# Lane marks made block by block in two fixed buffers, and zero stores spread over the tiles of counts

## The edit

The lane marks are written by one VectorE operation of 125 columns for each block, straight from the record's column, into a buffer with two places. They stand between the two parts of the source marks, and the first part signals through the lane mark that follows it. The cast of the lanes to 16 bits is gone, and so is the wait for the lane marks at the head of each pair of blocks. The records are loaded by one transfer and not by two. Of the 19 stores of zeros, up to two are issued behind the store of each finished tile, where all were issued before the first tile.

```diff
--- before.py
+++ after.py
@@ -460,55 +460,50 @@
 
         def count_matrix(Asb, edge_pairs):
 
-            B = 16
             recs = sb("recs", [S, SC, RW], F32, c)
-            w = sb("w", [S, SC, P], F16, c)
-            lane16 = sb("lane16", [S, SC], F16, c)
+            w = sb("w", [S, 2, P], F16, c)
             hot = sb("hot", [S, 2, N], F16, c)
             iota16 = sb("iota16", [S, N], F16, c)
             zero = sb("zero", [S, 512], F16, c)
             blank = sb("blank", [128, 2, D], F32, c)
+            blank_made, blank_put = sem("blank_made"), sem("blank_put")
             C0 = COLS[0][1]
-            ld, zeroed, ranked, copied, w_made, stored = (sem(n) for n in ("recs_loaded", "zeroed", "iota_copied", "lanes_copied", "lane_marks_made", "A_stored"))
-            hot_made = [sem(f"source_marks_made{j}") for j in range(2)]
-            used = [[sem(f"source_marks_used{j}{h}") for h in range(2)] for j in range(2)]
+            ld, zeroed, w_made, hot_made, stored = (sem(n) for n in ("recs_loaded", "zeroed", "first_columns_made", "last_columns_made", "A_stored"))
+            first_used = [sem(f"first_columns_used{h}") for h in range(2)]
+            used = [sem(f"marks_used{h}") for h in range(2)]
             tile_done, tile_kept = sem("tile_done"), sem("tile_kept")
-            blank_made, blank_put = sem("blank_made"), sem("blank_put")
             with nc.Block() as block:
                 @block.sync
                 def _(sp):
-                    for rows_ in (slice(0, 64), slice(64, S)):
-                        sp.dma_start(recs[rows_], table.rearrange("(p c) w -> p c w", p=S)[rows_]).then_inc(ld, 16)
+                    sp.dma_start(recs[:], table.rearrange("(p c) w -> p c w", p=S)).then_inc(ld, 16)
                     sp.wait_ge(blank_made, 1)
                     blanks = [x_slots.rearrange("(n u p) d -> n p u d", u=2, p=128)[n] for n in range(SLOT_TILES // 2)]
                     blanks += [y_slots.rearrange("(n u p) d -> n p u d", u=2, p=128)[n] for n in range(2 * N // 256, SLOT_TILES // 2)]
-                    for n, rows_ in enumerate(blanks):
-                        sp.dma_start(rows_, blank[:]).then_inc(blank_put, 16)
                     for t in range(T):
                         sp.wait_ge(tile_kept, t + 1)
                         sp.dma_start(A_dram[:, t, :], Asb[:, t, :]).then_inc(stored, 16)
+                        for rows_ in blanks[2 * t:2 * t + 2]:
+                            sp.dma_start(rows_, blank[:]).then_inc(blank_put, 16)
                     sp.wait_ge(blank_put, 16 * len(blanks))
                     sp.wait_ge(stored, 16 * T)
-
 
                 @block.vector
                 def _(dve):
                     nc.vector.memset(zero[:], 0.0).then_inc(zeroed, 1)
+                    nc.vector.tensor_copy(iota16[:], iota[:]).then_inc(zeroed, 1)
                     nc.vector.memset(blank[:], 0.0).then_inc(blank_made, 1)
-                    nc.vector.tensor_copy(iota16[:], iota[:]).then_inc(ranked, 1)
-                    dve.wait_ge(ranked, 1)
-                    dve.wait_ge(ld, 32)
-                    nc.vector.tensor_copy(lane16[:], recs[:, :, 0:1].rearrange("p c a -> p (c a)")).then_inc(copied, 1)
-                    dve.wait_ge(copied, 1)
+                    dve.wait_ge(zeroed, 2)
+                    dve.wait_ge(ld, 16)
                     for n in range(SC):
                         h = n % 2
-                        if n % B == 0:
-                            nc.vector.tensor_tensor(w[:, n:n + B], iota16[:, 0:P].unsqueeze(1).to_broadcast([S, B, P]),
-                                                    lane16[:, n:n + B].unsqueeze(2).to_broadcast([S, B, P]), ALU.is_equal).then_inc(w_made, B // 2)
-                        for j, (c0, c1) in enumerate(((0, C0), (C0, N))):
-                            if n >= 2:
-                                dve.wait_ge(used[j][h], n // 2)
-                            nc.vector.tensor_scalar(hot[:, h, c0:c1], iota16[:, c0:c1], recs[:, n, 1:2], None, ALU.is_equal).then_inc(hot_made[j], 1)
+                        dst = recs[:, n, 1:2]
+                        if n >= 2:
+                            dve.wait_ge(first_used[h], n // 2)
+                        nc.vector.tensor_scalar(hot[:, h, 0:C0], iota16[:, 0:C0], dst, None, ALU.is_equal)
+                        if n >= 2:
+                            dve.wait_ge(used[h], n // 2)
+                        nc.vector.tensor_scalar(w[:, h], iota16[:, 0:P], recs[:, n, 0:1], None, ALU.is_equal).then_inc(w_made, 1)
+                        nc.vector.tensor_scalar(hot[:, h, C0:N], iota16[:, C0:N], dst, None, ALU.is_equal).then_inc(hot_made, 1)
 
                 @block.tensor
                 def _(pe):
@@ -519,15 +514,14 @@
                         for j, (c0, cn) in enumerate(COLS):
                             nc.tensor.matmul(bank[0:P, 3 * (t % 2) + j, 0:cn], zero[:, 0:P], zero[:, 0:cn], start=True, stop=False, skip_group_check=True)
                         with pe.Fori(edge_pairs[t], edge_pairs[t + 1]) as n:
-                            pe.wait_ge(w_made, n + 1)
                             for h in range(2):
                                 for j, (c0, cn) in enumerate(COLS):
                                     if j < 2:
-                                        pe.wait_ge(hot_made[j], n * 2 + (h + 1))
-                                    last = nc.tensor.matmul(bank[0:P, 3 * (t % 2) + j, 0:cn], w[:, bass.ds(n * 2 + h, 1), :].rearrange("p a n -> p (a n)"),
-                                                            hot[:, h, c0:c0 + cn], start=False, stop=False, skip_group_check=True)
-                                    if j != 1:
-                                        last.then_inc(used[min(j, 1)][h], 1)
+                                        pe.wait_ge((w_made, hot_made)[j], n * 2 + (h + 1))
+                                    last = nc.tensor.matmul(bank[0:P, 3 * (t % 2) + j, 0:cn], w[:, h], hot[:, h, c0:c0 + cn], start=False, stop=False, skip_group_check=True)
+                                    if j == 0:
+                                        last.then_inc(first_used[h], 1)
+                                last.then_inc(used[h], 1)
 
                         nc.tensor.matmul(bank[0:P, 7, 0:2], zero[:, 0:P], zero[:, 0:2], start=True, stop=True).then_inc(tile_done, 1)
```

## The program it belongs to

```python
def _gcn_conv(x, W, b, src, dst, n):
    h = x @ W
    loop = jnp.arange(n, dtype=src.dtype)
    src2 = jnp.concatenate([src, loop])
    dst2 = jnp.concatenate([dst, loop])
    deg = jax.ops.segment_sum(jnp.ones_like(dst2, dtype=h.dtype), dst2, num_segments=n)
    dinv = jnp.where(deg > 0, jax.lax.rsqrt(deg), 0.0)
    norm = dinv[src2] * dinv[dst2]
    msgs = h[src2] * norm[:, None]
    out = jax.ops.segment_sum(msgs, dst2, num_segments=n)
    return out + b
...
neigh = jax.ops.segment_sum(feature[src], dst, num_segments=n)      # third graph layer
...
agg = jax.ops.segment_sum(x[s], d, num_segments=n)                  # fourth graph layer
```

## Where the time went without the edit

| what | before |
|---|---|
| median of three executions | 2588.02 us (2586.74 to 2588.85) |
| the profiled execution, time | 2588.36 us |
| its span | 2586.6 us |
| VectorE, TensorE busy in the span | 1469.9 us, 2012.8 us |
| first and last mark of the count stage start at | 282.9 and 423.3 us |
| the 352 marks of source columns on VectorE, busy | 133.4 us (72.7 + 60.7) |
| the 11 lane marks of 16 blocks each, busy | 24.6 us |

### Its profile

How to read it: one execution, slowest core, us unless ns; L and a number is a source line. 1 busy time by engine, 2 the same in 40 slices (tenths; PEclk the granted TensorE clock), 3 DMA queues, 4 the chain that set the end, 5 groups by cost and what they waited for, 6 DMA issues and landing times. The chain is left out here.

```text
span 2586.6 us, 29133 instructions
## 1 busy us (share of the span) xinstructions
PE 2012.8 (78%) x8195; PEld 1107.0 (43%) x8195; DVE 1469.9 (57%) x3116; ACT 729.1 (28%) x2620; POOL 787.7 (30%) x675
## 2 busy tenths in 40 slices
PE   4662588949498777498889999998768499599875
PEld 4662356527253222233344545444336254345443
DVE  8882696312467888687754586677532603812622
ACT  3531000113137888122220334345013100110121
POOL 0777100030304776477600163366210100000011
PEclk9997798969799999699999999999879799799987
DMA  6330510254344777577702000000054600010254
GB/s 94 78 82 4 190 49 29 98 167 160 113 140 141 219 215 190 159 210 210 174 26 63 9 1 1 1 1 1 0 185 166 167 0 0 23 45 0 83 182 149
DMA packets 141621, 247.42 MB, mean 96 GB/s; under 512 B 50637, under 2 KB 68911, under 8 KB 140250
## 3 DMA queue, kind: packets, MB, share of 16 engines
q0 software_dynamic: 51104, 113.76, 16.1%
q1 hardware_dynamic: 80174, 117.17, 14.8%
q10 hardware_dynamic: 10230, 15.14, 1.8%
HBM read 193.92 MB, written 52.01 MB: 95 GB/s over the span
## 5 line engine op out<-in xcount | busy, mean ns | idle before, releaser
L942 POOL DMA_INDIRECT x_slots<-xn,pos_i x40 | 48.1, 1203 | 816.1 <-ACT xn L1012 455.8
L558 PE MATMUL bank<-iota,ones 128*128 128x512 f32 (+1 forms) x200 | 93.0, 591 | 155.2 <-DVE x L1120 35.4
L1646 PE MATMUL bank<-pv,w 128*125 128x512 f32 x352 | 186.0, 644 | 15.9 <-DVE pv L1676 15.6
L2001 DVE TENSOR_REDUCE mxp<-bank 125x1 f32<-125x500 f32 (+1 forms) x240 | 123.5, 582 | 122.1 <-PE bank L1870 122.1
L1982 POOL TENSOR_TENSOR psum_k<-psum_k,pT 125x1250 f32<-125x1250 f32 x64 | 170.8, 2695 | 58.4 <-ACT pT L1964 58.3
L140 POOL DMA_INDIRECT edge_table<-rec,pos_i x157 | 153.8, 979 | 107.0 <-DVE pos_i L432 57.4
L1471 PE MATMUL bank<-q,wT 125*128 x528 | 144.1, 391 | 52.8 <-DVE prod L1485 42.2
L1452 ACT ACTIVATE prod<-prod 128x64 f32<-128x64 f32 x704 | 171.0, 244 | 41.2 <-DVE prod L1485 39.9
L1627 POOL DMA_INDIRECT vg<-v_rows,idx x160 | 151.3, 945 | 66.4 <-issue 45.1
L2110 PE MATMUL bank<-A,xn 125*128 125x500 f32 (+1 forms) x480 | 168.4, 512 | 1.4 <-PEq L569 1.4
L1964 ACT ACTIVATE pT<-pT 125x500 f32<-125x500 f32 (+1 forms) x240 | 119.1, 546 | 153.2 <-DVE pT L2027 153.2
(11 more groups left out here) (466 smaller groups left out, 3917.9 us busy)
## 6 DMA issues: line engine op xcount, KB each, us to landing
xs<-x_slots SPq DMA_DIRECT2D x32, 512.0 KB, 8.3
y_slots<-xs SPq DMA_DIRECT2D x51, 256.0 KB, 2.1
row<-edge_keys SPq DMA_DIRECT2D x20, 512.0 KB, 5.4
x_slots<-blank SPq DMA_DIRECT2D x14, 512.0 KB, 9.4
b2b<-in_L_ffn_b_dram SPq DMA_DIRECT2D x3, 2048.0 KB, 10.5
count_matrix<-A SPq DMA_DIRECT2D x10, 610.4 KB
A<-count_matrix SPq DMA_DIRECT2D x5, 1093.8 KB
w1s<-in_L_ffn_W_dram SPq DMA_DIRECT2D x8, 512.0 KB, 10.5
```

The costliest lines, as they stand in the source:

```text
L558: nc.tensor.matmul(bank[:, 7, 0:cols], ones[:], iota[:, 0:cols], start=True, stop=True)
L1646: nc.tensor.matmul(y, w[:, h], pv[:, h], start=False, stop=False, skip_group_check=True).then_inc(used[h], 1)
L2001: nc.vector.tensor_reduce(mxp[:, h, t, j:j + 1], bank[0:P, bank_of("s", m, t, j, h), 0:cn], X, ALU.max).then_inc(reduced, 1)
```

## Expected

The prediction took VectorE to set the pace while the counts are made. Its terms, +7 - 5 - 2 + 1.5, were summed to about +1 us, no change that counts; it expected 2588.5 us, between 2580 and 2598 us.

## Measured

Change in run time: -0.38%.

The changed kernel takes 2578.85 us (median of six, 2576.64 to 2580.18) against 2588.16 us for the kernel before, measured beside it (median of six, 2586.74 to 2589.63). The ratio is 0.9962, 95% interval 0.9949 to 0.9975: 9.3 us faster.

The account below looks back on a forecast made before the run.

Parts of the forecast that it names:

- a steady feed of TensorE: Marks made block by block, without 2 us batches, leave 3 to 4 us of VectorE's 8.7 us idle time, returning 5 us.
- The reading that VectorE set the pace: While the counts are made, VectorE sets the pace; TensorE finishes its block inside 0.62 us when its clock is high.
- The 0.62 us from pair to pair: Start-to-start time of a pair of source marks on VectorE where nothing disturbs it, less than 345 + 413 ns.
- The narrow lane mark: One 125-wide VectorE mark a block: estimated 243 ns, 173 ns with the overlap off, 30.5 us over 176 blocks.
- The forecast growth of VectorE's work: Lane marks on VectorE: 30.5 us block by block against 23.7 in batches, 7 us more.
- The trailing zero store: At the stage's end one zero store follows the last store of counts: about 1.5 us more.
- The earlier records: At the stage's start zero stores no longer run beside the load of the records, which land 1.5 to 2 us earlier.
- The way to slower: Small marks don't overlap and cost the whole 243 ns, 12 us more, about 2600 us; slower by over 0.2%: chance 0.3.
- The way to faster: A mark near 130 ns with the clock high throughout, about 2580 us; faster by over 0.2%: chance 0.24.

## Review

### Why the prediction was wrong

**The main cause.** The lane marks for 16 blocks at once kept VectorE for 2.2 us, TensorE stood still meanwhile, its granted clock came back low behind five of the eleven batches, and VectorE then waited for it. Lane marks made block by block end that: VectorE's own work in the stage grew by 5.6 us, but its waits for TensorE fell from 16.6 to 1.7 us. VectorE's own time is 0.583 us for a pair of source marks (0.258 and 0.325 us from start to start where lane marks are made for four blocks at a time) and 2.16 us for a batch of lane marks for 16 blocks. Before the change that is 176 x 0.583 + 11 x 2.16 = 126.4 us, and the stage took 143.0 us from the first batch at 280.69 us to the end of the last mark at 423.67 us. After it the work is 176 x 0.75 = 132.0 us and the stage took 133.7 us (278.93 to 412.60).

Of the 16.6 us of waits, 2.0 fell in the first round of 16 blocks, 3.4 in the five rounds at full clock, and 11.2 in the five where the clock fell behind the batch. That the long batches cause the waits is shown from both sides. With nothing changed but the batch, from 16 blocks to 4, the kernel before took 2575.74 instead of 2585.67 us. With an unused operation of the same 2.16 us put back ahead of every sixteenth block, the changed kernel took 2613.4 us, its granted clock fell to 0.86 in three stretches of 12 us, and VectorE's waits grew by 7.2 us on top of the 23.7 us of the operations themselves. They grew only where the clock was low: in stretches at 1.00 VectorE was busy 12.00 of 12.00 us.

**The account.** Own work +5.6 us, waits -14.9, the cast of the lanes -0.4, the records' earlier landing -1.3, the end of the stage +1.35: together -9.7 us, which is what separates TensorE's start on the next stage in the two traces (433.07 and 423.35 us). The medians differ by 9.3 us. The 16.6 us are those of one execution. With the transfers alone changed another execution, with the same batches, had 14.3 us and fewer stretches at low clock.

**The step that failed: how much waiting there was to win.** The forecast let a steady feed of TensorE return 5 us, out of the 8.7 us of idle time that the groups showed for VectorE before its source marks. That the batches starve TensorE and cost its clock was right. But the kernel before had 16.6 us of waits and not 8.7, and only 1.7 us stayed behind: the term was 14.9 us and not 5. The reading that VectorE set the pace, and that TensorE finished its block inside 0.62 us, was wrong.

- The 0.62 us from pair to pair was taken as VectorE's own pace "where nothing disturbs it". It was TensorE's. At full clock TensorE did 42 matmuls, 14 blocks, in 8.71 us, 0.62 us a block; with two buffers for the source marks VectorE could not run ahead, and its waits there, of 0.1 us and less, showed as no idle time. The first eight marks behind a batch came in 2.42 us, at 0.583 us a pair, and the next 24 in 7.47 us, at about 0.62. That hid about 0.5 us of waiting in every round of 16 blocks, even at full clock: the round took 11.97 us, the work in it 11.49. After the change VectorE needs 0.75 us a block, more than TensorE's 0.62, and waits only at the start.
- Where TensorE came back at 1.2 GHz, a round took up to 13.9 us, 2.4 us above the work in it, and part of that did not show as idle time either. In all, 8.7 of the 16.6 us showed as idle time.
- The forecast expected 3 to 4 us of waits to stay behind; 1.7 us did, most of them at the start, where TensorE's clock is still low in both kernels.

With 14.9 in place of 5, the forecast's sum is about -8.5 us, 2579.5 us. (Its terms as written add up to +1.5 us; it said about +1 and forecast 0.5 us above the 2588.02 us it started from.)

**What was right.** The narrow lane mark was priced at 173 ns from the durations of the wide marks less an overlap of 70 ns; it costs 0.167 us. Two small errors cancel in that: the mark lasts 251 ns and not 243, and neighbours overlap by 84 to 87 ns and not 70. The forecast growth of VectorE's work, 7 us, measured 5.6. The trailing zero store was put at 1.5 us, called its share of 14.62 us for fourteen stores, which is 1.04 us; the 1.5 us came out by luck. From the last store of counts to the next stage it takes 8.7 us with it and 7.2 us without it, on both sides of the change. The earlier records were put at 1.5 to 2 us, and measured 1.3 us in the changed kernel, 2.6 us with the transfers alone; between those two lie the other kernels with one load. The reason given for them, the zero stores that ran beside the load, is not shown: with all zero stores put first again, and one load, the records were there at 278.01 us. That kernel still issues them 0.8 us later than before, so whether the single load or this small delay brings the 2 us was not told apart. All transfers alone gave 1.6 us, ratio 0.9992 (0.9982 to 1.0001). In the changed kernel's account the earlier records (-1.3) and the later end (+1.35) cancel.

**The rivals.** The way to slower, narrow marks that don't overlap and cost all of their 243 ns, did not happen: the mark's duration is 251 ns, but the next starts 0.16 us after it. The way to faster, a mark near 130 ns with the clock high throughout, about 2580 us, is close to the measured 2578.85 us, but by luck. The mark was not that cheap, and 43 ns less over 176 blocks is 7.6 of the 8.5 us by which it lay below the forecast. Its other half did happen: the clock was high from 295 us on, and this brought most of the gain.

**The clock.** In the changed kernel the granted clock is 0.50 from 273 to 283 us, where TensorE starts after standing still, and 1.00 from 295 us on; those are 1.2 and 2.4 GHz. Before the change it was 0.86 over 344 to 368 us, in which TensorE twice stood still for 1.7 us. Why it fell behind five of the batches and not behind the others, with pauses of 1.69 to 1.89 us in the one case and up to 1.81 us in the other, stays open. The Trainium skill, "TensorE: Matmul & The Clock Gate", section "What's actually happening", says that the throttled state is the default and that activity releases it. This case's trace agrees.

### What to carry to other kernels

When two engines pass blocks through two buffers, the spacing of one's operations in a stretch without visible idle time is the slower engine's pace, not necessarily its own; read its own pace right behind a pause, when the buffers are free. A helper operation that serves many blocks at once saves little of its engine's time (23.7 against 29.4 us here) and makes the other engine stand still; small batches, or one for each block, keep it fed and, here, its clock up. Before rebuilding such a loop, try its batch size alone: going from 16 to 4 gave 9.9 us, as much as the whole change.

### What the runs showed of the hardware

- A stand of TensorE of only 1.7 to 1.9 us was followed by matmuls at 1.2 GHz after some batches and at 2.4 GHz after others of the same length, in one execution (six matmuls in 1.36 us behind 1.73 us, in 2.17 us behind 1.69 us). With stands of 0.15 to 0.26 us, in the kernel with batches of four blocks, the granted clock stayed at 1.00 from 295 us to the end of the stage.
- A signal on completion costs VectorE nothing that shows: with 176 more of them a block still took 0.75 us (2578.68 us in all). The Trainium skill, "VectorE: DVE Perf Modes", section "The DRAIN you can't avoid", reports the same of copies with and without a semaphore behind each; this run agrees for comparisons.
- A comparison of 16-bit values with two broadcast inputs took 2233 ns for 2000 columns, and one with a column's scalar 409 ns for 750: per column about 1.1 against 0.5 ns, and from 500 to 750 columns the second grew by only 66 ns.
